# Two-layer graph kernel on 8 cores: fp32 probabilities for the last two blocks, flag computed last, steps placed anew

## The chip, the cores and the metric

One Trainium2 chip, 8 cores. Every core runs the same program on its own 512 output nodes (the inputs are rotated so that a core's own nodes come first). The time is in device microseconds of the slowest core. Nothing is exchanged between cores.

## The reference

x is 4096 x 128, adj is 4096 x 4096, all fp32.

```
h   = relu(layernorm(x))
agg = adj @ h
msg = relu(agg @ W_msg.T + b_msg)
x1  = x + GRU(msg, h)                       # r, z by sigmoid, candidate by tanh
h1  = relu(layernorm(x1))
cos = beta * (h1 @ h1.T) / (|h1| |h1|.T + 1e-7)
P   = softmax(cos + (1 - adj) * -1e9, axis=1)
out = x1 + P @ h1
```

## The kernel before

A core needs the first layer for all 4096 nodes and the second for its own 512. The nodes are 32 tiles of 128, grouped in nine blocks: seven of four tiles and, at the end, two of two tiles (blocks 7 and 8, tiles 28 to 31).

The long loop reads adj.T in 64 loads of 1 MB, each cut in two pieces of 128 x 1024. A piece serves TensorE (PE) in one of two ways. A *whole* piece goes in as fp32 (line 1119). A *split* piece is first turned into an fp16 high part by ScalarE (ACT, line 510) and an fp16 low part by VectorE (DVE, line 729), and PE then makes three fp16 products of it (lines 1122 to 1124). `WHOLE_LOADS` names the whole loads of each group of eight.

Time is counted in *slots*. 256 slots are units of that loop (a unit is half a piece); a block of four tiles ends every 32 slots. Each engine runs through the slots in order and at each one emits the steps that a table places there: `STEP` for blocks 0 to 6, `PRE_STEP` for block 7, `LAST_STEP` for block 8, as offsets from the block's end. A slot is an order within one engine's queue, not a time; between engines only semaphores count.

When a block's sum is done it passes through a chain over three engines. ACT makes the message (line 518), PE the gate products (line 1129), ACT the gates, DVE reset part, argument, kept part, candidate's part and gate (lines 771 to 800), PE turns the result (`turn_gru`, line 1088), DVE adds it to x (`residual`, line 812) and takes the layer norm's statistics, ACT centres (line 543) and takes norms, PE turns the keys (line 1088), ACT and DVE make their fp16 high and low parts (lines 556, 884), and DVE takes inverse roots by a chain of twelve small steps (`inverse`, lines 842 to 860).

Each of the 32 tiles then goes through the second layer:

- `logits`: three fp16 products on PE (lines 1212 to 1214)
- `add_mask`: DVE adds the adjacency mask (line 916)
- `probs`: ACT takes the exponential twice, to fp16 and to fp32 (lines 584, 585)
- `probs_low`: DVE takes the fp16 remainder (line 931)
- `add_up`: DVE adds the fp32 probabilities to a running sum (line 925), for tiles below `SUMMED`
- `weigh`: PE multiplies them with the values, 12 fp16 products of 128 columns (lines 1227 to 1230); for tiles from `SUMMED` on, and for the running sum, PE adds the denominators with products of one column (line 1219)

The values are split in fp16 high and low parts too (lines 578, 894). After the last aggregation only the chain of blocks 7 and 8 and the last tiles remain; PE has extra products there whose results are not used (`LATE_FILL`, line 1258), and others at the start (`EARLY_FILL`, line 1088).

At the end, a flag tells whether the 1e-7 in the denominator counts. DVE takes the worst inverse norm (`worst_of_nodes`), PE turns it, DVE makes the flag (`choose_path`, lines 879, 880), and every engine reads the flag and jumps over a long general path that isn't run with these inputs:

```
pe.wait_ge(s_flag, 1)
...
with pe.If(pe.value_load(flag[0:1, 0:1]) > 0):
```

SP stores the output, reads the flag and waits for the store:

```
sp.wait_ge(s_o, 1)
sp.dma_start(out, o_sb[:, :, :]).then_inc(s_out, 16)
sp.wait_ge(s_flag, 1)
```

## Time and profile before

| | |
|---|---|
| Time, median of 3 runs | 336.16 us |
| Fastest of the 3 | 335.36 us |
| Profiled execution's own time | 336.32 us |
| Its span (slowest core, core 0) | 334.8 us |
| Spans of the other cores | 331.6 to 334.4 us |
| PE, DVE, ACT busy | 314.9, 283.7, 207.3 us |

The profile is of core 0. Times in the rows are us from the start of the span unless marked ns. The profiled execution took 1.5 us more than its span. A DVE or ACT instruction overlaps its predecessor a little, so the distance from start to start is less than its duration; a matmul's record holds its latency, so for PE the distance between starts is the cost in a stream. An fp32 product stands as two records.

### The profile page before, as it was taken

What the parts mean: (1) busy time and instruction counts of PE and PEld (TensorE: products, weight loads), DVE (VectorE), ACT (ScalarE), POOL (GpSimd) and SP (SyncE); (2) the same over time, 40 slices, a digit from 0 to 9 for tenths busy, and PEclk for the clock granted to TensorE, in tenths of its full rate; (3) what the DMA queues carried; (4) which work ended last, traced back from release to release, by engine and by line L of the source; (5) the groups of instructions that cost most, each with busy time, mean ns of one, the idle gap of its engine ahead of it and who ended that gap; (6) DMA issues with size and microseconds to landing.
All of it is one profiled execution on the core that took longest, in us unless ns stands there. A gap on an engine that the chain in (4) does not pass through costs nothing.

```text
span 334.8 us, 6413 instructions; the slowest of 8 cores (331.6 to 334.8 us)
## 1 busy us (share of the span) xinstructions
PE 314.9 (94%) x1735; PEld 181.8 (54%) x1735; DVE 283.7 (85%) x609; ACT 207.3 (62%) x390; POOL 1.2 (0%) x9
## 2 busy tenths in 40 slices
PE   3979999999999999999999999999999999998774
PEld 3745554444444554544445445444454678877763
DVE  3586969786989899889988998899889998888944
ACT  2634543455956884688568865887497747456531
POOL 1000000000000000000000000000000000000000
PEclk9999999999999999999999999999999999999898
DMA  6999888687993789768995899499948980300001
GB/s 157 257 343 342 272 301 253 241 277 256 256 350 144 249 276 333 275 219 266 321 326 197 258 311 347 169 292 311 351 144 291 312 288 4 126 1 3 2 0 37
DMA packets 11413, 76.66 MB, mean 229 GB/s; under 512 B 1520, under 2 KB 1648, under 8 KB 2416
## 3 DMA queue, kind: packets, MB, share of 16 engines
q1 hardware_dynamic: 10944, 76.16, 69.3%
q8 instruction: 16, 0.26, 0.3%
q14 instruction: 21, 0.17, 0.2%
q10 hardware_dynamic: 432, 0.07, 0.1%
HBM read 75.96 MB, written 0.26 MB: 228 GB/s over the span
## 4 chain that ended last, share of the span: by engine, by line
PE 78%; DVE 7%; issue 5%; DMA 4%; ACT 3%; DVEq 1%; SPq 0%; ACTq 0%
PE ps L1119 23%; PE ps L1129 11%; PE ps L1122 9%; PE ps L1124 9%; PE ps L1123 9%; DMA xs<-x_nodes 4%; PE ps L1088 3%; PE ps L1258 2%; PE ps L1212 2%; PE ps L1227 2%; PE ps L1214 2%; PE ps L1213 2%; PE ps L1230 2%; PE ps L1229 2%; PE ps L1148 1%
## 5 line engine op out<-in xcount | busy, mean ns | idle before, releaser
L729 DVE SCALAR_TENSOR_TENSOR split_lo<-adj_ring,split_hi 128x1024 f16<-128x1024 f32 x76 | 91.0, 1217 | 0.6 <-ACT split_hi L510 0.6
L1119 PE MATMUL ps<-adj_ring,h_then_message_parts 128*128 128x512 f32 (+1 forms) x216 | 88.7, 546 | 0.6 <-DVE h_then_message_parts L713 0.6
L510 ACT ACTIVATE split_hi<-adj_ring 128x1024 f16<-128x1024 f32 x76 | 75.2, 1042 | 0.0
L1123 PE MATMUL ps<-split_lo,message_parts_hi 128*128 128x512 f16 (+1 forms) x172 | 60.9, 354 | 0.0
L1124 PE MATMUL ps<-split_hi,message_parts_lo 128*128 128x512 f16 (+1 forms) x172 | 60.9, 354 | 0.0
L1122 PE MATMUL ps<-split_hi,message_parts_hi 128*128 128x512 f16 (+1 forms) x172 | 60.9, 354 | 0.0
L1119 PEld LDWEIGHTS ps<-adj_ring,h_then_message_parts 128*128 128x128 f32 x216 | 39.6, 190 | 31.1 <-issue 28.1
L584 ACT ACTIVATE p_hi<-p,p_bias 128x512 f16<-128x512 f32 x32 | 22.9, 716 | 17.5 <-DVE p L916 17.5
L1123 PEld LDWEIGHTS ps<-split_lo,message_parts_hi 128*128 128x128 f16 x172 | 16.8, 98 | 19.1 <-issue 8.3
L1122 PEld LDWEIGHTS ps<-split_hi,message_parts_hi 128*128 128x128 f16 x172 | 16.8, 98 | 16.6 <-issue 6.0
L916 DVE SCALAR_TENSOR_TENSOR p<-ps,keys_part_of_logits,mask_ring 128x512 f32<-128x512 f32 x32 | 23.9, 746 | 2.1 <-PE ps L1214 1.2
L1124 PEld LDWEIGHTS ps<-split_hi,message_parts_lo 128*128 128x128 f16 x172 | 16.8, 98 | 16.0
L1129 PE MATMUL ps<-msgT,wT 128*128 128x512 f32 (+1 forms) x54 | 23.7, 548 | 1.3 <-ACT zT L530 1.3
L1227 PE MATMUL ps<-xs,p_hi 128*128 128x128 f16 x128 | 23.1, 219 | 0.8 <-DVE p_lo L931 0.8
L1129 PE MATMUL ps<-hT_then_keys,wT 128*128 128x512 f32 (+1 forms) x54 | 23.4, 545 | 0.0
L1230 PE MATMUL ps<-xs,p_lo 128*128 128x128 f16 x128 | 23.1, 219 | 0.0
L1229 PE MATMUL ps<-xs,p_hi 128*128 128x128 f16 x128 | 23.1, 219 | 0.0
L585 ACT ACTIVATE p<-p,p_bias 128x512 f32<-128x512 f32 x32 | 22.6, 707 | 0.0
L931 DVE TENSOR_TENSOR p_lo<-p,p_hi 128x512 f16<-128x512 f32 x32 | 21.9, 684 | 0.3 <-ACT p L585 0.3
L534 ACT ACTIVATE nT<-tT,bias 128x512 f32<-128x512 f32 (+1 forms) x9 | 6.1, 675 | 23.6 <-DVE tT L778 23.6
L925 DVE TENSOR_TENSOR p_sum<-p_sum,p 128x512 f32<-128x512 f32 x28 | 19.1, 684 | 0.0
L543 ACT ACTIVATE z<-x_rest,mean_neg 128x128 f32<-128x128 f32 x28 | 9.1, 391 | 15.8 <-DVE mean_neg L833 15.8
(128 smaller groups left out, 442.5 us busy)
## 6 DMA issues: line engine op xcount, KB each, us to landing
adj_ring<-adj_t SPq DMA_DIRECT2D x62, 1024.0 KB, 9.8
mask_ring<-adj_t SPq DMA_DIRECT2D x8, 1024.0 KB, 7.3
xs<-x_nodes SPq DMA_DIRECT2D x2, 512.0 KB, 10.5
xs<-x_nodes SPq DMA_DIRECT2D x1, 768.0 KB, 15.9
wT<-weights_t SPq DMA_DIRECT2D x1, 384.0 KB, 27.1
xs<-x_nodes SPq DMA_DIRECT2D x1, 256.0 KB, 3.6
out_nodes<-x_rest SPq DMA_DIRECT2D x1, 256.0 KB, 2.5
message_weights_by_rows<-weights_t ACTq DMA_DIRECT2D x1, 64.0 KB, 3.8
```

Of the source, the lines that this page charges most:

```text
L510: nc.scalar.activation(split_hi[:, split_buffer(n), :], piece(n), ACT.Copy, scale=A_SCALE).then_inc(s_hi, 1)
L584: nc.scalar.activation(p_hi[:, t % PB, :], p32[:, t % PB, :], ACT.Exp, bias=p_bias[:, :], scale=NEG)
L729: nc.vector.scalar_tensor_tensor(out=split_lo[:, split_buffer(n), :], in0=piece(n), scalar=A_SCALE, in1=split_hi[:, split_buffer(n), :], o ...
L916: nc.vector.scalar_tensor_tensor(out=p32[:, t % PB, :], in0=LOG[t % 2], scalar=part[:, t:t + 1], in1=masks(g)[:, t % Q, :], op0=ALU.mult, ...
L1119: last = nc.tensor.matmul(sums, lhsT=u0[:, j, :], rhs=piece(n)[:, part], start=j == 0, stop=j == NT - 1)
L1122: nc.tensor.matmul(sums, lhsT=u0_hi[:, j, :], rhs=hi, start=j == 0, stop=False)
L1123: nc.tensor.matmul(sums, lhsT=u0_hi[:, j, :], rhs=lo, start=False, stop=False)
L1124: last = nc.tensor.matmul(sums, lhsT=u0_lo[:, j, :], rhs=hi, start=False, stop=j == NT - 1)
L1129: return nc.tensor.matmul(dst, lhsT=wT[:, w, :], rhs=rhs, start=start, stop=stop, skip_group_check=True)
L1227: nc.tensor.matmul(sums, lhsT=block_cols(hi, r), rhs=vals_hi[:, t, :], start=t == 0 and r == 0, stop=False, skip_group_check=True)
L1229: nc.tensor.matmul(sums, lhsT=block_cols(hi, r), rhs=vals_lo[:, t, :], start=False, stop=False, skip_group_check=True)
L1230: last = nc.tensor.matmul(sums, lhsT=block_cols(lo, r), rhs=vals_hi[:, t, :], start=False, stop=final, skip_group_check=True)
```

## The change

1. For tiles from `WHOLE_FROM` = 28 on (blocks 7 and 8) ACT takes one exponential, to fp32, instead of two; `probs_low`, the high and the low part of the values fall away; the values are written as fp32 into `xs`; `weigh` makes four fp32 products of 128 columns and, for the denominators, four fp32 products of one column.
2. `SUMMED` goes from 28 to 25: tiles 25 to 27 have their denominators made on PE from the fp16 parts, and `add_up` is left out for them.
3. The lengths and inverse norms of block 8 and `worst_of_nodes` come behind the last `add_mask`; PE's turn of the worst norm stands ahead of the last `weigh`; `choose_path` comes behind the output.
4. All places are chosen anew: the three step tables, `SUM` 6 to 8, `WEIGH` 14 to 17, `WHOLE_LOADS`, `EARLY_FILL`, `LATE_FILL`.

```diff
-WHOLE_LOADS = ((), (0, 1, 3, 5, 6), (3, 5), (3, 5), (3, 5), (3, 5), (3, 5), (3, 5, 6))
+WHOLE_LOADS = ((3,), (0, 1, 3, 5, 6), (3, 5), (3, 5), (2, 5, 6), (3, 5), (2, 5), (2, 5, 6))
...
 STEP = {
-    "msgT": 0, "r, z and hn products": 2, "r, z and hn": 4, "in product": 4, "reset part": 2, "kept part": 8,
-    "candidate's argument": 7, "candidate": 7, "gate": 8, "gru turned": 9, "residual": 9, "norms": 14,
-    "values high": 32, "keys turned": 14, "keys high": 16, "keys low": 13, "values low": 30, "norms kept": 24,
-    "h parts": -1, "centred": 13, "candidate's part": 8, "statistics": 9, "aggregated": 9, "means": 9, "inverse": 13,
-    "inverse's end": 14, "lengths": 15, "values": 28,
+    "msgT": 1, "r, z and hn products": 1, "r, z and hn": 5, "in product": 3, "reset part": 3, "kept part": 7,
+    "candidate's argument": 4, "candidate": 6, "gate": 7, "gru turned": 9, "residual": 9, "norms": 14,
+    "values high": 28, "keys turned": 15, "keys high": 21, "keys low": 14, "values low": 31, "norms kept": 28,
+    "h parts": -4, "centred": 14, "candidate's part": 7, "statistics": 9, "aggregated": 9, "means": 9, "inverse": 12,
+    "inverse's end": 15, "lengths": 15, "values": 27,
 }
...
 LAST_STEP = {
-    "msgT": 6, "r, z and hn products": 14, "r, z and hn": 15, "in product": 18, "reset part": 13, "kept part": 14,
-    "candidate's argument": 15, "candidate": 20, "gate": 19, "gru turned": 27, "residual": 20, "norms": 31,
-    "values high": 45, "keys turned": 32, "keys high": 40, "keys low": 38, "values low": 45, "norms kept": 41,
-    "h parts": 14, "centred": 27, "candidate's part": 19, "statistics": 20, "aggregated": 20, "means": 20,
-    "inverse": 29, "inverse's end": 40, "lengths": 41, "values": 43,
+    "msgT": 10, "r, z and hn products": 12, "r, z and hn": 15, "in product": 19, "reset part": 14, "kept part": 14,
+    "candidate's argument": 14, "candidate": 18, "gate": 17, "gru turned": 26, "residual": 18, "norms": 35,
+    "values high": 41, "keys turned": 30, "keys high": 37, "keys low": 34, "values low": 57, "norms kept": 42,
+    "h parts": 7, "centred": 27, "candidate's part": 17, "statistics": 20, "aggregated": 21, "means": 22,
+    "inverse": 34, "inverse's end": 36, "lengths": 42, "values": 40,
 }
-EARLY_FILL, FILL_AFTER = (14, 7, 6), (0,)
-LATE_FILL = ((22, 56), (28, 68), (37, 10), (50, 24), (69, 60))
+EARLY_FILL, FILL_AFTER = (11, 13, 9), (0,)
+LATE_FILL = ((25, 2), (30, 48), (58, 24), (61, 24), (63, 36), (68, 60))
...
-ADD, EXP, SUM, LOW, WEIGH = 1, 6, 6, 6, 14
+ADD, EXP, SUM, LOW, WEIGH = 1, 6, 8, 6, 17
 SPACING, TAIL_SPACING = 8, 4
-SUMMED = NT - R
+SUMMED = 25
+WHOLE_FROM = TILE0[NB - 2]
...
-            nc.scalar.activation(p_hi[:, t % PB, :], p32[:, t % PB, :], ACT.Exp, bias=p_bias[:, :], scale=NEG)
+            if t < WHOLE_FROM:
+                nc.scalar.activation(p_hi[:, t % PB, :], p32[:, t % PB, :], ACT.Exp, bias=p_bias[:, :], scale=NEG)
...
+            dve.wait_ge(s_inv, (INVERSE - 1) * (g + 1))
...
-            if s == FLAG_SLOT:
-                worst_of_nodes()
-            if s == FLAG_SLOT + 5:
-                choose_path()
             if s in ADD_AT:
                 add_mask(ADD_AT[s])
-            if s in LOW_AT:
+                if ADD_AT[s] == NT - 1:
+                    norms_high(NB - 1)
+                    keep_norms(NB - 1)
+                    worst_of_nodes()
+            if s in LOW_AT and LOW_AT[s] < WHOLE_FROM:
...
         output(s_pv, s_o)
+        choose_path()
...
+        def add_whole(t, probs):
+
+            for r in range(R):
+                last = nc.tensor.matmul(block_cols(OUT, r), lhsT=block_cols(probs, r), rhs=xs[:, t, :], start=False,
+                                        stop=t == NT - 1, skip_group_check=True)
+            return last
...
             if t >= SUMMED:
-                add_to_denominators(hi, ones16, False, False)
-                last = add_to_denominators(lo, ones16, False, t == NT - 1)
+                if t < WHOLE_FROM:
+                    add_to_denominators(hi, ones16, False, False)
+                    add_to_denominators(lo, ones16, False, False)
+                else:
+                    last = add_to_denominators(p32[:, t % PB, :], ones, False, t == NT - 1)
...
-            add_weighted(t, hi, lo).then_inc(s_pv, 1)
+            if t < WHOLE_FROM:
+                add_weighted(t, hi, lo).then_inc(s_pv, 1)
+            else:
+                add_whole(t, p32[:, t % PB, :]).then_inc(s_pv, 1)
...
-            if s == FLAG_SLOT + 2:
-                pe.wait_ge(s_worst, 1)
-                pe.wait_ge(s_t, NB)
-                turn(block_cols(GA, 0), m_rep[:, 0, :]).then_inc(s_worst_ps, 1)
             if s in WEIGH_AT:
+                if WEIGH_AT[s] == NT - 1:
+                    pe.wait_ge(s_worst, 1)
+                    pe.wait_ge(s_t, NB)
+                    turn(block_cols(GA, 0), m_rep[:, 0, :]).then_inc(s_worst_ps, 1)
                 weigh(WEIGH_AT[s])
```

## Rows read from the trace of the kernel before

**Rows 1.** Stretch of core 0: length, busy PE, PEld, DVE, ACT, POOL; granted clock, DMA.

```profile
180.00:200.00 20.00, 20.00 (x94) 9.88 (x93) 19.98 (x27) 15.23 (x22) 0.00 (x0) 1.00 0.94 302
```

**Rows 2.** PE in order of time: the turn of block 3's GRU.

```profile
170.76 0.63 PE L1088 MATMUL ps<-ident,gT 128*128 128x128 f32 x4 [0.17 <-issue]
```

**Rows 3.** DVE in order of time, around the same turn.

```profile
169.71 0.69 DVE L800 TENSOR_TENSOR gT<-dT,tT 128x512 f32<-128x512 f32 x1 [0.17 <-DVE tT L789]
170.32 0.68 DVE L931 TENSOR_TENSOR p_lo<-p,p_hi 128x512 f16<-128x512 f32 x1
170.92 0.69 DVE L925 TENSOR_TENSOR p_sum<-p_sum,p 128x512 f32<-128x512 f32 x1
171.57 0.69 DVE L812 SCALAR_TENSOR_TENSOR x_rest<-ps,xs 128x512 f32<-128x512 f32 x1
```

**Rows 4.** DVE in order of time: tile 27's addition, block 8's gate, tile 31's addition.

```profile
305.66 0.75 DVE L916 SCALAR_TENSOR_TENSOR p<-ps,keys_part_of_logits,mask_ring 128x512 f32<-128x512 f32 x1 [0.27 <-PE ps L1230]
...
313.26 0.42 DVE L800 TENSOR_TENSOR gT<-dT,tT 128x256 f32<-128x256 f32 x1 [0.17 <-DVE tT L789]
...
326.18 0.75 DVE L916 SCALAR_TENSOR_TENSOR p<-ps,keys_part_of_logits,mask_ring 128x512 f32<-128x512 f32 x1 [0.17 <-issue]
```

**Rows 5.** ACT in order of time: block 8 centred, tile 31's first exponential.

```profile
316.55 0.69 ACT L543 ACTIVATE z<-x_rest,mean_neg 128x128 f32<-128x128 f32 x2 [0.49 <-DVE mean_neg L833]
...
327.07 0.72 ACT L584 ACTIVATE p_hi<-p,p_bias 128x512 f16<-128x512 f32 x1 [0.60 <-DVE p L916]
```

**Rows 6.** PE of core 0 in order of time, from the second late fill on.

```profile
314.29 5.59 PE L1258 MATMUL ps<-q_hi 128*128 128x128 f16 x68
319.71 1.00 PE L1219 MATMUL ps<-ones,p_sum 128*128 128x1 f32 x8
320.58 0.24 PE L1219 MATMUL ps<-ones,p_hi 128*128 128x1 f16 x4
...
321.45 0.39 PE L1088 MATMUL ps<-ident,z 128*128 128x128 f32 x2
...
323.10 0.38 PE L1212 MATMUL ps<-q_hi,hT_then_keys 128*128 128x512 f16 x1
...
326.26 0.30 PE L1088 MATMUL ps<-ident,own_max_repeated 128*128 128x128 f32 x1 [1.70 <-DVE own_max_repeated L875]
...
330.23 0.22 PE L1230 MATMUL ps<-xs,p_lo 128*128 128x128 f16 x1
```

**Rows 7.** PE of core 3 in order of time: the same fill.

```profile
314.51 3.96 PE L1258 MATMUL ps<-q_hi 128*128 128x128 f16 x68
```

**Rows 8.** Stretch of core 0 within that fill, columns as in Rows 1.

```profile
316.00:318.00 2.00, 2.00 (x22) 2.00 (x20) 1.83 (x5) 1.36 (x7) 0.00 (x0) 0.50 0.00 0
```

**Rows 9.** The end by instruction: flag, store, PE's read and jump (cores 0, 1), ACT's jump.

```profile
L880 DVE TENSOR_SCALAR eps_counts_flag<-worst_norm_inv x1: 154/154/154, 328.2 to 328.2; 128x1 int32<-128x1 f32 x1
331.76 0.34 SPq L449 DMA_DIRECT2D out_nodes<-x_rest  x1
L1327 PEldq TENSOR_LOAD <-eps_counts_flag x1: 484/484/484, 329.6 to 329.6; - x1
L1327 PEldq COMPARE_BRANCH  x1: 3852/3852/3852, 330.3 to 330.3; - x1
L1327 PEldq COMPARE_BRANCH  x1: 3377/3377/3377, 327.2 to 327.2; - x1
L648 ACTq COMPARE_BRANCH  x1: 54/54/54, 328.9 to 328.9; - x1
```

**Rows 10.** Chain in time: four fp32 128-column products, one fp16 512-column product, four whole units.

```profile
23.44 0.89 PE ps L1148 x8
75.87 0.22 PE ps L1122
249.83 3.43 PE ps L1119 x8
```

**Rows 11.** Groups by form: count, busy us, mean ns, idle before.

```profile
L729 DVE SCALAR_TENSOR_TENSOR split_lo<-adj_ring,split_hi 128x1024 f16<-128x1024 f32 x76 | 91.0, 1217 | 0.6 <-ACT split_hi L510 0.6
```

More of the change, by code:

```diff
@@ L48 @@
+    "candidate's argument": 4, "candidate": 6, "gate": 7, "gru turned": 9, "residual": 9, "norms": 14,
+    "values high": 28, "keys turned": 15, "keys high": 21, "keys low": 14, "values low": 31, "norms kept": 28,
+    "h parts": -4, "centred": 14, "candidate's part": 7, "statistics": 9, "aggregated": 9, "means": 9, "inverse": 12,
+    "inverse's end": 15, "lengths": 15, "values": 27,
 }
 QUERY_STEP = {
-    "h1 normalised": 23, "queries turned": 24, "queries high": 24, "queries low": 25,
+    "h1 normalised": 24, "queries turned": 24, "queries high": 25, "queries low": 25,
@@ L51 @@
 }
 PRE_STEP = {
-    "msgT": 8, "r, z and hn products": 6, "r, z and hn": 12, "in product": 8, "reset part": 9, "kept part": 9,
-    "candidate's argument": 9, "candidate": 12, "gate": 10, "gru turned": 11, "residual": 12, "norms": 19,
-    "values high": 39, "keys turned": 20, "keys high": 19, "keys low": 21, "values low": 40, "norms kept": 35,
-    "h parts": 4, "centred": 19, "candidate's part": 10, "statistics": 12, "aggregated": 13, "means": 13,
-    "inverse": 18, "inverse's end": 26, "lengths": 29, "values": 33,
+    "msgT": 5, "r, z and hn products": 4, "r, z and hn": 10, "in product": 6, "reset part": 8, "kept part": 8,
@@ L58 @@
+    "candidate's argument": 8, "candidate": 12, "gate": 9, "gru turned": 11, "residual": 11, "norms": 21,
+    "values high": 31, "keys turned": 22, "keys high": 22, "keys low": 22, "values low": 56, "norms kept": 44,
+    "h parts": 4, "centred": 18, "candidate's part": 8, "statistics": 12, "aggregated": 13, "means": 13,
+    "inverse": 17, "inverse's end": 26, "lengths": 36, "values": 31,
 }
 LAST_STEP = {
-    "msgT": 6, "r, z and hn products": 14, "r, z and hn": 15, "in product": 18, "reset part": 13, "kept part": 14,
@@ L570, in values @@
             if o:
-                act.wait_ge(s_vl, o)
+                act.wait_ge(s_vl, min(o, block_of(WHOLE_FROM)))
             for r in range(BLOCKS[o]):
-                last = nc.scalar.activation(h1[:, r, :], z1[:, r, :], ACT.Copy, scale=h_scale[:, r:r + 1])
+                value = h1[:, r, :] if TILE0[o] < WHOLE_FROM else xs[:, TILE0[o] + r, :]
+                last = nc.scalar.activation(value, z1[:, r, :], ACT.Copy, scale=h_scale[:, r:r + 1])
             last.then_inc(s_h1, 1)
@@ L631, in _ @@
                 values(AT["values"][s])
-            if s in AT["values high"]:
+            if s in AT["values high"] and TILE0[AT["values high"][s]] < WHOLE_FROM:
                 values_high(AT["values high"][s])
@@ L1011, in _ @@
                 queries_low()
-            if s in AT["lengths"]:
+            if s in AT["lengths"] and AT["lengths"][s] < NB - 1:
                 norms_high(AT["lengths"][s])
-            if s in AT["norms kept"]:
+            if s in AT["norms kept"] and AT["norms kept"][s] < NB - 1:
                 keep_norms(AT["norms kept"][s])
-            if s in AT["values low"]:
+            if s in AT["values low"] and TILE0[AT["values low"][s]] < WHOLE_FROM:
                 values_low(AT["values low"][s])
@@ L1079, in _ @@
                 general_logits(t)
-                general_probs_low(t)
+                if t < WHOLE_FROM:
+                    general_probs_low(t)
             dve.wait_ge(s_gpv, NT)
@@ L1320, in general_weigh @@
         def general_weigh(t):
[L1321 to L1325 removed]
+            if t < WHOLE_FROM:
+                pe.wait_ge(s_glo, t + 1)
+                add_to_denominators(p_hi[:, 0, :], ones16, t == 0, False)
+                add_to_denominators(p_lo[:, 0, :], ones16, False, False)
+                add_weighted(t, p_hi[:, 0, :], p_lo[:, 0, :]).then_inc(s_gpv, 1)
+            else:
+                pe.wait_ge(s_gp, t + 1)
+                add_to_denominators(p32[:, 0, :], ones, False, t == NT - 1)
+                add_whole(t, p32[:, 0, :]).then_inc(s_gpv, 1)
         with pe.If(pe.value_load(flag[0:1, 0:1]) > 0):
```

22 lines of the change are left out of this document (12 added, 10 removed).

## Prediction

> **What bounds the kernel now.** Three views, in this order. First the table of stretches: in the long loop, to about 298 us, PE is busy nearly all the time at a granted clock of 1.00. DVE is no cheaper there: from 180 to 200 us it was busy 19.98 of 20 us [rows 1]. Both engines are full, so the next thing to read is who waits for whom. PE in order of time shows one short wait per block, 0.17 us ahead of the turn of the GRU [rows 2] (the same 0.17 stands at blocks 1 to 4). DVE in order of time shows why: the gate starts at 169.71, PE's turn follows 1.05 us later, and DVE has no gap between the gate, a low part, a running sum and the residual [rows 2, 3]. So DVE sets the pace of a block and PE is 0.17 us faster: a microsecond lost on DVE in this loop is lost for good, a microsecond of PE nearly so.
>
> Third, the last 37 us, a chain through DVE, PE and ACT. DVE runs without pause to block 8's gate at 313.26 [rows 4]. ACT has block 8 centred at 317.24 (316.55 + 0.69) [rows 5], but PE turns its keys only at 321.45, since the second late fill, the denominators and a tile's products stand ahead in its queue [rows 6]. On core 0 the fill took 5.42 us from start to start, on core 3 3.8 [rows 6, 7]: core 0 had the lower clock level, 0.50, within it [rows 8]. The keys then lead to tile 30's products at 323.10, tile 31's addition at 326.18, PE's last product at 330.23 and the store at 331.76 [rows 4, 6, 9]. Span 334.8; the profiled execution took 336.32, the median 336.16, so I sum against 336.32 and take off 0.16 at the end.
>
> **The long loop.** *One whole load more.* The lists count 54 whole pieces where there were 52 (the first list changes nothing, its loads are whole anyway). Four whole units took 3.43 us; split they are 12 products of 0.22, 2.6. PE +0.85; DVE loses two low parts of 1.2 us [rows 10, 11], in the chunk of block 4 alone.
>
> *The gate's cover.* Before, DVE has a low part and a running sum between gate and residual, and they end just as PE's turn arrives (171.57) [rows 3]. With `SUM` at 8 the running sum moves behind the residual and behind a split piece's low part. The gate, PE's turn and its way back take as long as before, so 0.65 us (170.92 to 171.57) of DVE is uncovered in each block. `weigh`, which moves three slots later, only lets PE arrive at the turn earlier. What is queued behind DVE's wait is everything else of DVE's: statistics, low parts, additions; PE pays at the next turn. A second such wait may come: ACT's high part of the keys now stands behind two split pieces, and DVE's low part of it doesn't move. By ACT's and DVE's durations I make that 0 to 0.25 us per block and take 0.
>
> Where it counts: three intervals between turns (blocks 1 to 2, 2 to 3, 5 to 6) are paced by DVE and pay 0.65 each, 1.95. The interval from 3 to 4 has the extra whole load: DVE gains 2.4 there, PE needs 0.85 less the 0.17 it used to wait, +0.7. From 4 to 5 that gain is used up, 0. Sum **+2.6**. Bounds: +0.7 if DVE's wait is hidden, +4 with the second wait.
>
> *At no cost.* Six more early fill turns stand ahead of PE's waits for x; uncovered they are 0.7 (6 by 0.11 [rows 10]). SP's loads change order by one place and wait for ring space as before; POOL's queue is untouched.
>
> **The tail, at the clock of 1.00.** (a) Three running sums leave DVE's queue ahead of block 8's gate, 3 by 0.6 [rows 3]; with them go three waits of 0.27 to 0.30 at the additions of tiles 25 to 27 (one shown [rows 4]), as PE and ACT now run ahead. Gate about −2.5. (b) From the gate to the centred values +0.5: tile 29's addition moves in between the residual and the statistics. (c) Keys turned: of the late fills the four at 58 to 68 lie behind the last slot and never run; 50 products stay of 158. The 48 ahead of the keys take 2.7 us at 0.056 each [rows 7] and end about when the values come, at 315.3. The wait of 2.6 us on a core at full clock (4.2 on core 0 [rows 5, 6]) goes down to 0.2: −2.4. (d) The keys' low part now stands behind six steps of the inverse roots; from the keys' turn to tile 30's products 2.9 us instead of 1.65 [rows 6]: +1.25. (e) Tile 29's fp32 products stand between the products of tiles 30 and 31. Four fp32 products of 128 columns take 0.89 [rows 10], the eight records of the fp32 denominators 0.87 [rows 6]: 1.76 per tile, where fp16 takes 0.67 + 0.2. Tile 31's addition +0.45. (f) From tile 31's addition to PE's last product, before 4.05 [rows 4, 6]. One of two exponentials of 0.72 (0.6 of the path [rows 5]) and DVE's low part with its way (0.8) go, the fp32 products cost +0.9. But the worst norm is worked out behind that addition, and PE's turn of it stands ahead of the last `weigh`: PE waits about 0.4 longer than for the exponential. −0.2.
>
> Sum −2.5 + 0.5 − 2.4 + 1.25 + 0.45 − 0.2 = **−2.9**. The other savings (four exponentials, the low parts, the split values) lie beside this. A core that drops a clock level pays 1.6 us before (5.42 − 3.8). After, PE stands idle for some 2.3 us ahead of block 8's turn, where fills stood; I assume the slowest core again pays about 1.6. Bounds: 1.6 less if none falls, 1.6 more if it falls again in the fp32 products.
>
> **The end.** Before, the flag is made at 328.17, ahead of the output. PE reads it, and its jump over the general path took 3.85 us on core 0, 3.38 on core 1, beginning at 330.3 [rows 9]; it ended at 334.1, as the store landed. So the jump was hidden under the output and the store. After, `choose_path` stands behind the output: nothing queues behind it on DVE but DVE's own jump, yet PE, ACT and SP all wait for the flag. From the store's issue: flag +0.5 (its two steps), PE's read 0.5 and 0.15 to the jump, jump 3.4 to 3.85, drain and barrier 0.3: the span ends 4.85 to 5.3 us behind the issue of the store, against 3.0 before (331.76 to 334.78). **+2.2**, with 1.8 to 2.3 as its spread and 0 if the jump is short.
>
> ACT's jump took 0.054 us [rows 9], so a jump need not be long. The Trainium skill has a rule for either: Advanced Engine Details and Errata, Control Flow Timing, gives a compare-and-branch about 108 ns, by which this end would cost nothing and the sum be 336.0; Runtime: NRT & Kernel Launch, Instruction fetch mechanics, says that a taken branch to code not yet fetched waits for a fetch. PE's rows agree with the second.
>
> **The sum.** 336.3 + 2.6 − 2.9 + 2.2 = 338.2; on the median's footing **338.0 us**.
>
> **Rivals.** *A, the loop keeps PE's pace.* DVE's 0.65 is made up elsewhere, so the loop pays the whole load alone: 336.3 + 0.7 − 2.9 + 2.2 = 336.3. For it: PE's and DVE's paces differ by 0.17 only. Against: no gap on DVE to make it up from [rows 1, 3]. *B, the jump is short or begins earlier:* 336.3 + 2.6 − 2.9 = 336.0, with A 334.1, faster than before. For it: ACT's 0.054. Against: 3.4 and 3.85 on two cores. *C, DVE waits for the keys.* On ACT the keys' high part stands behind two pieces' high parts, and these wait for loads and split buffers. If DVE's low part of the keys then waits 1.3 us or more in each of six blocks, that is some 8 us: 346, slower by over 2%. It decides from about 0.9 us a block (6 by 0.9 more on 338). Against it: the pieces' buffers are free long before. *D, the tail alone counts:* the flag hidden, the loop at PE's pace and no clock drop, 332.5.
>
> **Chances.** Forecast 0.5 (336.8 to 339.8), A 0.2 (335 to 336.8), B 0.12 (334 to 336), C 0.05 (over 343), D 0.05, anything between forecast and C 0.08. The range leaves out C, most of D and a part of the last: 333.8 to 341. Two per cent, about what a measurement of this kernel can tell from no change, is 6.7 us, so the forecast, A and B all lie within it: faster 0.03, same 0.92, slower 0.05.
>
> **What would show it.** The loop: DVE idle ahead of the residual by about 0.6 in blocks 1 to 6, PE idle at the turn growing from 0.17, and the last aggregation at about 300.4 instead of 297.8. Right (c): the keys of block 8 turned within 0.5 us of the centred values. (f): PE's last `weigh` behind the turn of the worst norm. The end: PE's jump starting behind the store's issue and ending last. Wrong: a last aggregation at or before 298.5 (A), PE's jump under 1 us (B), a wait of DVE ahead of line 884 (C).

## The result, and the profile after

The changed kernel took 337.34 us (median of 6 runs, 336.95 to 337.75), the kernel before 335.36 us beside it: a ratio of 1.0057, 95% interval 1.004 to 1.0073. One of six executions of the kernel before took 379.67 us in a slower state of the chip and is left out of that, while the 336.16 that the forecast stood on is a median of three with it among them. The forecast was 338.0 on 336.16, a ratio of 1.0055. The total is right to 0.7 us, and that is luck: start and loop together came out 1.5 us cheaper than forecast, the tail gave 1.3 less, and the two errors cancel.

The stretches below are medians over the eight cores of one profiled execution each, from the starts of the instructions named (for the end, to the end of the span). Two rows are taken from the cores without a clock drop; what the drop adds is told below.

| stretch, us | before | after | change | forecast |
|---|---|---|---|---|
| start of the span to the first aggregation | 15.1 | 15.8 | +0.7 | 0 |
| first to last aggregation | 281.6 | 282.0 | +0.4 | +2.6 |
| last aggregation to block 8's gate | 15.5 | 13.9 | -1.6 | -2.5 |
| gate to the second centred tile | 3.6 | 4.2 | +0.6 | +0.5 |
| that to tile 31's addition, no drop | 7.7 | 7.1 | -0.6 | -0.7 |
| tile 31's addition to the store's issue, no drop | 5.6 | 5.6 | 0.0 | -0.2 |
| store's issue to the end of the span | 2.95 | 5.25 | +2.3 | +2.2 |

The changes add up to +1.8 us; the two medians differ by 2.0 (337.34 - 335.36). The two profiled executions differ by 1.0 only (337.35 us with a span of 335.8, and 336.32 with 334.8): the one of the kernel before was slower than the five that are counted.

**The start.** The first aggregation comes 0.7 us later, but that is given back at once. PE of core 5, before and then after, at its turn of the message weights and at the first and the fifth aggregation product:

```profile
9.24 0.45 PE L1088 MATMUL ps<-ident,message_weights_by_rows 128*128 128x128 f32 x1 [4.08 <-DVE message_weights_by_rows L704]
...
15.21 1.04 PE L1119 MATMUL ps<-mask_ring,h_then_message_parts 128*128 128x512 f32 x2
...
18.91 1.02 PE L1119 MATMUL ps<-mask_ring,h_then_message_parts 128*128 128x512 f32 x2
```

```profile
8.51 0.45 PE L1096 MATMUL ps<-ident,message_weights_by_rows 128*128 128x128 f32 x1 [3.95 <-DVE message_weights_by_rows L707]
...
14.80 1.10 PE L1127 MATMUL ps<-mask_ring,h_then_message_parts 128*128 128x512 f32 x2
...
18.18 1.02 PE L1127 MATMUL ps<-mask_ring,h_then_message_parts 128*128 128x512 f32 x2
```

From the turn of the weights it is 5.97 and 6.29 us to the first product, but 9.67 in both to the fifth. By the medians over the cores the 65th product comes 46.5 us behind that turn before and 46.7 after, and the last one 241.2 and 242.1 behind the 65th. Counted from there the loop costs +0.85.

**The loop.** DVE of core 0 in order of time (start, length, then in brackets the idle time before and who ended it), at the gates of blocks 2 and 3:

```profile
134.90 0.69 DVE L803 TENSOR_TENSOR gT<-dT,tT 128x512 f32<-128x512 f32 x1 [0.17 <-DVE tT L792]
135.51 0.69 DVE L935 TENSOR_TENSOR p_lo<-p,p_hi 128x512 f16<-128x512 f32 x1
136.76 0.69 DVE L815 SCALAR_TENSOR_TENSOR x_rest<-ps,xs 128x512 f32<-128x512 f32 x1 [0.56 <-PE ps L1096]
...
169.23 0.69 DVE L803 TENSOR_TENSOR gT<-dT,tT 128x512 f32<-128x512 f32 x1 [0.17 <-DVE tT L792]
169.84 1.22 DVE L732 SCALAR_TENSOR_TENSOR split_lo<-adj_ring,split_hi 128x1024 f16<-128x1024 f32 x1
170.97 0.69 DVE L935 TENSOR_TENSOR p_lo<-p,p_hi 128x512 f16<-128x512 f32 x1
171.58 0.69 DVE L815 SCALAR_TENSOR_TENSOR x_rest<-ps,xs 128x512 f32<-128x512 f32 x1
```

At block 2 the running sum of [rows 3] is gone and DVE waits 0.56 us, as forecast. At block 3 a split piece's low part has taken its place, and there is no wait. Blocks 1, 2 and 4 are like the first (0.56, 0.56, 0.79), blocks 3, 5 and 6 like the second. PE, core 0, at the turns of blocks 2 and 4, which answer to [rows 2]:

```profile
135.96 0.63 PE L1096 MATMUL ps<-ident,gT 128*128 128x128 f32 x4 [0.65 <-DVE gT L803]
...
204.85 0.60 PE L1096 MATMUL ps<-ident,gT 128*128 128x128 f32 x4
```

PE waits 0.65 at block 2, and at no turn of blocks 3 to 7: there PE sets the pace. Rival C's sign shows too, small: DVE waits for the keys (line 884 before, 888 now), by the medians 0.4 us in block 1, 0.5 in block 2 and under 0.1 in the others, where I took 0. DVE of core 0 in block 2:

```profile
146.23 0.69 DVE L888 SCALAR_TENSOR_TENSOR hT_then_keys<-ps,hT_then_keys 128x512 f16<-128x512 f32 x1 [0.45 <-ACT hT_then_keys L556]
```

**The tail.** DVE of core 5, one of the two cores whose granted clock stayed at 1.00 until after the last products. It answers to [rows 4]:

```profile
297.92 0.17 DVE L845 TENSOR_SCALAR ln_va<-n 128x2 f32<-128x2 f32 x1 [0.66 <-ACT rT L551]
...
308.54 0.75 DVE L920 SCALAR_TENSOR_TENSOR p<-ps,keys_part_of_logits,mask_ring 128x512 f32<-128x512 f32 x1 [0.25 <-PE ps L1238]
...
310.39 0.42 DVE L803 TENSOR_TENSOR gT<-dT,tT 128x256 f32<-128x256 f32 x1 [0.17 <-DVE tT L792]
```

The running sums are gone, but not the waits: 0.66 for ACT's squared sums is new, and two of 0.25 (shown) and 0.27 stay. Then PE of the same core, which answers to [rows 6]:

```profile
311.18 0.41 PE L1096 MATMUL ps<-ident,gT 128*128 128x128 f32 x2 [2.65 <-DVE gT L803]
...
312.29 2.84 PE L1283 MATMUL ps<-q_hi 128*128 128x128 f16 x48
315.21 0.41 PE L1096 MATMUL ps<-ident,z 128*128 128x128 f32 x2
...
318.11 0.38 PE L1220 MATMUL ps<-q_hi,hT_then_keys 128*128 128x512 f16 x1 [0.64 <-DVE hT_then_keys L888]
...
323.69 0.30 PE L1096 MATMUL ps<-ident,own_max_repeated 128*128 128x128 f32 x1
323.93 1.02 PE L1227 MATMUL ps<-ones,p 128*128 128x1 f32 x8
```

The keys are turned at 315.21, 0.26 us behind the centred values (314.26 + 0.69). From there to tile 30's products it takes 2.9 us, and the turn of the worst norm stands right ahead of the last tile's denominators.

**The clock.** The page's row of granted clock (40 slices, tenths) shows the drop in the tail:

```profile
PEclk9999999999999999999999999999999999999597
```

Between the gate and the store three cores had 0.50 (1.2 GHz) for 3.4 us before, and paid 1.64 us each, since it met the long fill. After, six cores had it, beginning between 311 and 314, at the gap of 2.65 us or just behind it: four for 3.4 us, paying 0.3 to 0.5, and two for 6.8 us, paying 1.65 (32.4 us from the last aggregation to the store, where core 5 took 30.72).

**The end.** Core 0, answering to [rows 9]: the store, then PE's jump, DVE's jump, and the drains, which are the engines' next instructions in the profile (count, then least, median and most ns, then when).

```profile
330.48 0.35 SPq L449 DMA_DIRECT2D out_nodes<-x_rest  x1
...
L1356 PEldq TENSOR_LOAD <-eps_counts_flag x1: 772/772/772, 331.0 to 331.0; - x1
L1356 PEldq COMPARE_BRANCH  x1: 3617/3617/3617, 331.8 to 331.8; - x1
...
L1075 DVEq COMPARE_BRANCH  x1: 72/72/72, 331.8 to 331.8; - x1
...
L1365 SPq DRAIN  x1: 7/7/7, 332.8 to 332.8; - x1
L1365 DVEq DRAIN  x1: 44/44/44, 335.4 to 335.4; - x1
L1365 PEldq DRAIN  x1: 73/73/73, 335.5 to 335.5; - x1
```

SP has seen the store land by 332.8. PE's jump ends at 335.4, and DVE, whose own jump is booked at 0.07, reaches its next instruction only at 335.4 as well. On the other cores DVE gets there between 1.2 us ahead of PE and 0.4 behind it.

### The profile page after: what moved, and what is told of

It reads as the page before. It is cut to its first block, busy times and chain, and to the rows that moved or that the text cites. A ratio compares the mean times of both kernels' runs of the same rounds, so it can differ in the third digit from the quotient of the medians.

```text
span 335.8 us, 6179 instructions; the slowest of 8 cores (332.5 to 335.8 us)
## 1 busy us (share of the span) xinstructions
PE 315.4 (94%) x1637; PEld 182.3 (54%) x1637; DVE 276.1 (82%) x598; ACT 201.2 (60%) x382; POOL 1.2 (0%) x9
## 4 chain that ended last, share of the span: by engine, by line
PE 85%; DVE 5%; issue 4%; ACT 3%; DMA 1%; DVEq 0%; ACTq 0%
PE ps L1127 27%; PE ps L1137 11%; PE ps L1130 9%; PE ps L1132 9%; PE ps L1131 9%; PE ps L1096 5%; PE ps L1156 2%; PE ps L1220 2%; PE ps L1222 2%; PE ps L1221 2%; PE ps L1235 2%; PE ps L1238 2%; PE ps L1237 2%; PE ps L1283 1%; DMA xs<-x_nodes 1%
## 5 line engine op out<-in xcount | busy, mean ns | idle before, releaser
L1127 PE MATMUL ps<-adj_ring,h_then_message_parts 128*128 128x512 f32 (+1 forms) x224 | 92.2, 549 | 0.6 <-DVE h_then_message_parts L716 0.6
L732 DVE SCALAR_TENSOR_TENSOR split_lo<-adj_ring,split_hi 128x1024 f16<-128x1024 f32 x74 | 89.1, 1218 | 0.3 <-ACT split_hi L510 0.3
L1131 PE MATMUL ps<-split_lo,message_parts_hi 128*128 128x512 f16 (+1 forms) x168 | 59.4, 354 | 0.0
L1130 PE MATMUL ps<-split_hi,message_parts_hi 128*128 128x512 f16 (+1 forms) x168 | 59.4, 354 | 0.0
L586 ACT ACTIVATE p_hi<-p,p_bias 128x512 f16<-128x512 f32 x28 | 20.0, 715 | 29.8 <-DVE p L920 29.8
L1132 PEld LDWEIGHTS ps<-split_hi,message_parts_lo 128*128 128x128 f16 x168 | 16.4, 98 | 15.5
L1238 PE MATMUL ps<-xs,p_lo 128*128 128x128 f16 x112 | 20.7, 222 | 0.0
L1237 PE MATMUL ps<-xs,p_hi 128*128 128x128 f16 x112 | 20.7, 222 | 0.0
L1235 PE MATMUL ps<-xs,p_hi 128*128 128x128 f16 x112 | 20.7, 222 | 0.0
L935 DVE TENSOR_TENSOR p_lo<-p,p_hi 128x512 f16<-128x512 f32 x28 | 19.2, 685 | 0.0
L907 DVE SCALAR_TENSOR_TENSOR mask_ring<-mask_ring,one_less_own_max 128x2048 f32<-128x2048 f32 x8 | 18.3, 2284 | 0.0
L929 DVE TENSOR_TENSOR p_sum<-p_sum,p 128x512 f32<-128x512 f32 x25 | 17.1, 685 | 0.0
## 6 DMA issues: line engine op xcount, KB each, us to landing
xs<-x_nodes SPq DMA_DIRECT2D x1, 768.0 KB, 15.8
```

The source lines that it names most:

```text
L732: nc.vector.scalar_tensor_tensor(out=split_lo[:, split_buffer(n), :], in0=piece(n), scalar=A_SCALE, in1=split_hi[:, split_buffer(n), :], o ...
L1127: last = nc.tensor.matmul(sums, lhsT=u0[:, j, :], rhs=piece(n)[:, part], start=j == 0, stop=j == NT - 1)
L1130: nc.tensor.matmul(sums, lhsT=u0_hi[:, j, :], rhs=hi, start=j == 0, stop=False)
L1131: nc.tensor.matmul(sums, lhsT=u0_hi[:, j, :], rhs=lo, start=False, stop=False)
L1132: last = nc.tensor.matmul(sums, lhsT=u0_lo[:, j, :], rhs=hi, start=False, stop=j == NT - 1)
L1235: nc.tensor.matmul(sums, lhsT=block_cols(hi, r), rhs=vals_hi[:, t, :], start=t == 0 and r == 0, stop=False, skip_group_check=True)
```

## The experiments

All ratios are to the kernel before, on the same chip. The expectations number a block by the chunk that is summed beside it, one higher than the block in the turn, which this text uses: their 4, 6 and 7 are blocks 3, 5 and 6 here. Their 54 and 52 "whole loads" are pieces, two to a load.

**1. The flag ahead of the output.**

```diff
+        choose_path()
         dve.wait_ge(s_dps, 1)
         output(s_pv, s_o)
-        choose_path()
```

> The changed kernel with one edit: the two steps that make the flag stand ahead of the output on DVE's queue instead of behind it. Theory (the end costs what the traces show, 5.25 us from the store's issue to the end of the span against 3.0 before, because PE's jump of 3.4 to 3.9 us begins only when the output is done): the jump starts with PE's last product, ends before the store has landed, and the span ends about 3.0 us behind the store's issue; the time falls by 2.2 us, to about 335.1 (0.999 of the kernel before). Rival 1 (the flag on DVE's queue now delays the output, since it waits for PE's turn of the worst norm): the reciprocal of the denominators starts 0.3 us or more later and the gain is 1.9 or less. Rival 2 (something else holds the end, not the jump): the span still ends about 5 us behind the store's issue, and the time stays at 337.3 (1.0057).

Measured: 335.27 us, 0.9993 (0.9975 to 1.0011). The span ends 2.84 us behind the store's issue, and PE's jump begins before it:

```profile
L1356 PEldq COMPARE_BRANCH  x1: 3932/3932/3932, 326.6 to 326.6; - x1
...
328.51 0.34 SPq L449 DMA_DIRECT2D out_nodes<-x_rest  x1
```

The time from tile 31's addition to the store stays 5.59, so the flag delays nothing. The end's +2.3 is the flag's place and nothing else.

**2. What makes the jump long.**

```diff
-            for t in range(NT):
+            for t in range(2):
                 general_product(t)
...
-            for t in range(NT):
+            for t in range(2):
                 if t % Q == 0:
```

> The changed kernel with the general path, which these inputs don't take, cut to two tiles instead of 32 on PE and on DVE (on inputs that need it this kernel wouldn't compute them). Nothing that runs is changed but the distance of the two jumps over that path. Theory (the jump is long because it leads to code that lies far off and isn't in the engine's store yet, as the 16 KB instruction fetches at the end suggest): PE's jump takes 0.05 to 0.5 us instead of 3.4 to 3.9, DVE's drain follows its jump within 0.5 us instead of 2.8 to 3.6, the span ends about 2.9 us behind the store's issue, as SP's wait for the store is then last, and the time falls by 2.3 us to 335.0 (0.9985). Rival 1 (a jump that is taken costs PE and DVE the same whatever its distance): 3.4 to 3.9 and 2.8 stay, 337.3 (1.0057). Rival 2 (part of each): jumps of 1 to 2.5 us, 335.5 to 336.5.

Measured: 334.94 us, 0.9970 (0.9949 to 0.9991), as the theory said.

```profile
L1356 PEldq COMPARE_BRANCH  x1: 356/356/356, 329.2 to 329.2; - x1
...
L1075 DVEq COMPARE_BRANCH  x1: 72/72/72, 329.2 to 329.2; - x1
...
L1365 DVEq DRAIN  x1: 60/60/60, 329.7 to 329.7; - x1
```

The jump's length goes with the code it leads over: 3.62 us over 32 tiles (3.34 to 3.94 on the eight cores), 0.36 over two on every core, and DVE is at its drain 0.5 us behind its jump instead of 3.6. The span ends 2.58 us behind the store's issue. In the Trainium skill, Runtime: NRT & Kernel Launch, Instruction fetch mechanics says that a taken branch to a page that isn't loaded waits for a fetch; these rows agree. What the runs show is the length; that fetching takes the time is argued. The Trainium skill's Advanced Engine Details and Errata, Control Flow Timing, gives about 108 ns for a compare-and-branch; PE's rows are 356 to 3932 ns, and the measurement decides.

**3. The running sum's place alone, on the kernel before.**

```diff
-ADD, EXP, SUM, LOW, WEIGH = 1, 6, 6, 6, 14
+ADD, EXP, SUM, LOW, WEIGH = 1, 6, 8, 6, 14
```

> The kernel before with one edit: the running sum stands two slots later (SUM 8 instead of 6). Theory of the forecast (the running sum covers the way of the gate through PE, a microsecond lost on DVE in the loop is lost for good): with the lists of whole loads of before, no split piece's low part stands between gate and residual, so DVE waits 0.55 to 0.8 us ahead of the residual in each of blocks 1 to 6 and PE pays at the turns of blocks 2 to 6: five times 0.6, +3.0 us, 339.2 (1.009). Rival (DVE makes it up elsewhere, PE sets the pace): DVE waits, but PE's idle time at the turns stays at 0.2, and the time grows by 0.5 us or less (1.0015 or less). In both the tail changes by under 0.5 us.

Measured: 338.44 us, 1.0085 (1.0059 to 1.0110). First to last aggregation 284.9 us, +3.3. DVE and PE of core 0 at block 3:

```profile
170.21 0.69 DVE L800 TENSOR_TENSOR gT<-dT,tT 128x512 f32<-128x512 f32 x1 [0.17 <-DVE tT L789]
170.82 0.68 DVE L931 TENSOR_TENSOR p_lo<-p,p_hi 128x512 f16<-128x512 f32 x1
172.07 0.69 DVE L812 SCALAR_TENSOR_TENSOR x_rest<-ps,xs 128x512 f32<-128x512 f32 x1 [0.57 <-PE ps L1088]
```

```profile
171.27 0.63 PE L1088 MATMUL ps<-ident,gT 128*128 128x128 f32 x4 [0.77 <-DVE gT L800]
```

The forecast's mechanism is shown: gate to residual takes 1.86 us as before, with 0.57 of it uncovered, and PE waits 0.77 or 0.78 at the turns of blocks 1 to 5 and 0.72 at block 6.

**4. The lists of whole loads alone, on the kernel before.**

```diff
-WHOLE_LOADS = ((), (0, 1, 3, 5, 6), (3, 5), (3, 5), (3, 5), (3, 5), (3, 5), (3, 5, 6))
+WHOLE_LOADS = ((3,), (0, 1, 3, 5, 6), (3, 5), (3, 5), (2, 5, 6), (3, 5), (2, 5), (2, 5, 6))
```

> The kernel before with one edit: the lists of whole loads of the changed kernel (54 whole loads instead of 52, and in blocks 4, 6 and 7 one at place 2 where 3 was). Theory now: PE gets 0.85 us more work, DVE 2.4 us less, and with the third load whole in block 4 PE no longer waits at the turns of blocks 4 to 6 (0.17, 0.17 and 0.53 us before): the loop from the first to the last aggregation grows by 0.85 - 0.7 = about 0.2 us, the time stays within 0.3 us (1.000 to 1.001). Forecast (the interval that holds the extra load pays 0.85 less 0.17, nothing is gained later): +0.7 us (1.002). Rival (the split piece at place 3 that now stands between gate and residual in blocks 4, 6 and 7, 1.22 us of DVE on top of the running sum, makes the residual late and PE waits for it): over +1 us (1.003 or more).

Measured: 348.36 us, 1.0391 (1.0361 to 1.0421). Theory and forecast missed by 12 us; the rival's "over 1 us" holds the number, but not by its reason. DVE of core 1 ahead of block 3's gate:

```profile
166.53 0.68 DVE L778 TENSOR_TENSOR tT<-ps,tT 128x512 f32<-128x512 f32 x1
169.15 1.23 DVE L729 SCALAR_TENSOR_TENSOR split_lo<-adj_ring,split_hi 128x1024 f16<-128x1024 f32 x1 [1.93 <-ACT split_hi L510]
```

and PE of the same core at the turn behind it:

```profile
172.81 1.08 PE L1088 MATMUL ps<-ident,gT 128*128 128x128 f32 x4 [2.71 <-DVE gT L800]
```

With the old places the low part of the newly split piece stands not behind the gate but between the candidate's argument and the gate. ACT makes its high part only behind the candidate, which itself waited for that argument; DVE therefore sits 1.93 us ahead of it, and PE 2.71 us at the turn. Blocks 5 and 6 have the same wait of DVE, and PE waits 3.06 and 2.75 there: with block 3 that is 7.7 us more than before, of the loop's 13.5. Behind each of the three waits the granted clock falls to 0.50 for 3.4 us (172.6, 247.7 and 285.2 on core 1). Core 4 shows two of these drops less than core 1, and its loop is 2.7 us shorter, so a drop costs some 1.4 us here. The extra whole load adds 0.85. So the low part is a cover or a block according to its side of the gate, and lists and places belong together.

**5. The old lists in the changed kernel.** The diff of 4, taken back in the kernel after.

> The changed kernel with one edit: the lists of whole loads of before (52 whole loads, those at places 3 and 5 in every block from 2 to 6). Theory now (the new lists put a split piece's low part between gate and residual in blocks 4, 6 and 7, and that is why the forecast's 0.65 us a block didn't reach PE there): DVE waits about 0.55 us ahead of the residual in blocks 2 to 7, PE's idle time at each turn is 0.6 to 0.8 us, and the loop from first to last aggregation takes 284 to 285 us as with SUM 8 alone in the kernel before (284.9), against 282.1: the time grows by 2 to 3 us, to 339.5 (1.012). Theory of the forecast (place and list don't matter for the cover, only the whole load counts): the time falls by 0.7 us, to 336.6 (1.003). Rival (the other steps' new places need the new lists, as the lists alone cost 12.6 us with the old places): 5 us or more (over 1.02).

Measured: 338.27 us, 1.0087 (1.0058 to 1.0116); first to last aggregation 284.2 us. DVE waits 0.56 us ahead of the residuals of blocks 1 to 6 (0.39 at block 4). The stretch grew as the theory said (284 to 285); the time grew by 1.0 only, since the gate comes 0.33 us earlier behind the last aggregation, and no core here took more than 30.91 from the last aggregation to the store. Median of the time from gate to gate, us:

```text
gate to gate       1-2    2-3    3-4    4-5    5-6
before            34.43  34.15  34.14  34.50  34.17
after             35.01  34.33  34.31  34.37  34.45
3, SUM 8 alone    35.03  34.75  34.75  34.75  34.77
5, old lists      35.01  35.10  34.73  34.73  34.73
6, SUM back       35.01  34.33  34.31  34.53  35.06
```

From block 2 on the lists save 0.3 to 0.8 us a block; without them the loop costs +2.6 against before. That this is the forecast's figure is chance: the forecast's 2.6 holds 0.7 for a whole load that this kernel doesn't have.

**6. The running sum back in its place in the changed kernel.**

```diff
-ADD, EXP, SUM, LOW, WEIGH = 1, 6, 8, 6, 17
+ADD, EXP, SUM, LOW, WEIGH = 1, 6, 6, 6, 17
```

> The changed kernel with one edit: the running sum goes back two slots (SUM 6 instead of 8). Theory now (in blocks 4, 6 and 7 of the changed kernel the low part of a split piece, 1.22 us, stands between gate and residual as cover, so that only the turn at the start of block 3 paid, 0.65 us of PE's idle time): DVE's waits of 0.56 to 0.79 us ahead of the residual in blocks 2, 3 and 5 go, PE's idle time at that turn falls to 0.2, the loop from first to last aggregation falls from 282.1 to about 281.6 and the time by 0.5 us (1.004 of the kernel before). Theory of the forecast (every block pays 0.65 of DVE's, three intervals reach PE): the loop falls by 2 us and the time to 335.4 (1.000). Rival (the running sum in its old place comes on top of the low part in blocks 4, 6 and 7, and delays what is queued behind): no gain or a loss of up to 1 us (1.006 to 1.009).

Measured: 337.38 us, 1.0068 (1.0039 to 1.0096), no gain; first to last aggregation 283.1, and from the 65th product on 0.84 us more than in the changed kernel. Even the interval from 1 to 2 keeps its 35.01: DVE no longer waits ahead of block 2's residual, but then waits longer for ACT's keys, 1.01 us where the changed kernel has 0.45.

```profile
146.57 0.69 DVE L888 SCALAR_TENSOR_TENSOR hT_then_keys<-ps,hT_then_keys 128x512 f16<-128x512 f32 x1 [1.01 <-ACT hT_then_keys L556]
```

This is the wait of rival C, smaller: 0.64 to 1.01 us in four blocks, where the rival had 1.3 in six. From block 4 on the sum comes on top of the low part, and the last two intervals grow. My theory of a 0.5 us gain fell, and so did the forecast's of 2.

**7. Three running sums back ahead of the gate** (on 6).

```diff
-SUMMED = 25
+SUMMED = 28
```

> The changed kernel with two edits: SUM 6 as in the run above, and SUMMED 28 instead of 25, so that three running sums (tiles 25 to 27) stand ahead of block 8's gate on DVE again and PE leaves out 24 small fp16 denominators. To be compared with the run above, which differs by SUMMED alone. Forecast (three sums and three waits): block 8's gate comes 2.5 us later behind the last aggregation, and the time grows by 2.5 (about 1.011 to 1.012 of the kernel before). Theory now (three sums by 0.6 are 1.8; of the waits only part was saved, since after the change DVE waits 0.66 us for ACT's squared sums and 0.25 and 0.27 elsewhere, which the sums would fill again): gate 1.3 to 1.6 us later, time +1.3 to 1.6 (1.008 to 1.009). Rival (the gate isn't on the path to the end, PE's fill and queue are): gate later, but keys of block 8 turned at the same time, and the time within 0.3 us of the run above.

Measured: 341.59 us, 1.0185 (1.0158 to 1.0211), some 4 us over experiment 6. The gate comes 15.32 us behind the last aggregation instead of 13.86: +1.46, as the theory from the two traces said and not 2.5. Most of the rest is the clock, which the theory's 1.3 to 1.6 us for the whole had left out. PE's gap ahead of block 8's turn grows from 2.65 us,

```profile
314.65 0.66 PE L1096 MATMUL ps<-ident,gT 128*128 128x128 f32 x2 [4.73 <-DVE gT L803]
```

all eight cores have 0.50 behind it, and the slowest needs 35.57 us from the last aggregation to the store instead of 32.07.

**8. The gap filled.**

```diff
-LATE_FILL = ((25, 2), (30, 48), (58, 24), (61, 24), (63, 36), (68, 60))
+LATE_FILL = ((25, 42), (30, 48), (58, 24), (61, 24), (63, 36), (68, 60))
```

> The changed kernel with one edit: 42 filling products instead of 2 ahead of block 8's turn of the GRU, where PE stands idle for 2.65 us on every core (40 by 0.056 us are 2.2 us, so they should end before the gate does). Theory (this gap lets the granted clock fall to 0.5 on six of eight cores, for 3.4 us on four of them and 6.8 us on two, and costs these 0.4 and 1.6 us from the last aggregation to the store's issue: 31.0 to 31.25 and 32.4 against 30.75 on the two cores without it): no core drops in the tail, all take 30.7 to 30.9 there, and the slowest core gains about 1.0 us: 336.3 (1.003 of the kernel before). Rival 1 (the drop comes from something else, for instance the waits ahead of the tiles' products or the fp32 products): the clock falls as often as now and the time stays at 337.3 (1.0057). Rival 2 (the fill delays the turn): the turn of block 8 comes later than 0.8 us behind the start of the gate, and the time grows by up to 0.5.

Measured: 337.25 us, 1.0044 (1.0026 to 1.0063), which cannot be told from 1.0057: the gain of 1.0 that the theory gave didn't come. The drop at the gap is gone from all cores, as the theory said, and six of eight take 30.73 or 30.74 us to the store. Two fell to 0.50 later, at 327.8 and 326.4, within the last products, and paid 0.55 and 1.46; the one at 326.4 is the slowest core (336.0). What brings these later drops isn't shown. The turn isn't delayed.

**9. The end in fp16 again.** The split values of the last two blocks are made at the places of before (39 and 40, 45 and 45).

```diff
-WHOLE_FROM = TILE0[NB - 2]
+WHOLE_FROM = NT
...
-    "values high": 31, ... "values low": 56,
+    "values high": 39, ... "values low": 40,
...
-    "values high": 41, ... "values low": 57,
+    "values high": 45, ... "values low": 45,
```

> The changed kernel with the last two blocks' probabilities and values split into two fp16 parts again (the threshold lies behind the last tile; the split values of the last two blocks are made in the slots that the kernel before used); all else as changed, the denominators from tile 25 on by fp16 products. Forecast's terms for the fp32 end, taken back: tile 31's addition 0.45 earlier (1.76 us of fp32 products per tile become 0.87), from that addition to PE's last product +0.5 (one exponential 0.6 and DVE's low part 0.8 come back, 0.9 of fp32 products go): together 0 to +0.1 us, 337.3 to 337.4 (1.0057 to 1.006). Rival 1 (four exponentials, four low parts and the split values on DVE and ACT are on the path, since the tail is a chain through both): +1 us or more (1.009 or more). Rival 2 (PE is the longer one in the tail, fp32 products cost more than the splits): -0.5 us or better (1.004 or less).

Measured: 339.78 us, 1.0130 (1.0107 to 1.0153), 2.4 us over the changed kernel, where the forecast's terms gave 0 to 0.1. Tile 31's addition comes 0.91 us earlier behind the centred values (forecast 0.45) but the centred values 0.48 later, and from the addition to the store it takes 6.28 us on two cores and 7.6 on the six with a clock drop there, against 5.59. PE (core 3) waits for DVE's low part of the values:

```profile
325.00 0.24 PE L1227 MATMUL ps<-ones,p_hi 128*128 128x1 f16 x4 [3.28 <-DVE xs L898]
```

So in these places the path waits for the split values; that the exponentials cost it nothing isn't shown. In the span this is 0.6 us (slowest cores 336.0 to 336.8 against 335.4 to 336.2). The other 1.8 lie outside it: time less span is 3.4 us in each of the six runs, 1.5 to 1.65 in every other kernel. Why, stays open.

**10. The worst norm's turn behind the last products.**

```diff
+                weigh(WEIGH_AT[s])
                 if WEIGH_AT[s] == NT - 1:
...
-                weigh(WEIGH_AT[s])
```

> The changed kernel with one edit: PE's turn of the worst norm stands behind the last tile's products instead of ahead of them (the flag stays behind the output). Theory (term (f), the turn costs PE 0.4 us ahead of the last tile): from the last addition to the store's issue 5.2 us instead of 5.59, and the time falls by 0.4 to 336.9 (1.0045). Rival 1 (the exponential is what the last tile waits for, the turn only fills the wait): 5.59 stays, and the time stays at 337.3. Rival 2 (the flag now comes later, since PE's turn follows the products and DVE's reduction stands behind the output anyway): from the store's issue to the end of the span over 5.5 us, and the time grows.

Measured: 336.97 us, 1.0036 (1.0014 to 1.0059). From the addition to the store 5.10 us instead of 5.59 on the cores without a drop there, and what PE now waits for ahead of the last tile is the exponential (core 0):

```profile
324.42 0.80 PE L1227 MATMUL ps<-ones,p 128*128 128x1 f32 x6 [0.23 <-ACT p L587]
```

The turn costs 0.49. In the time this is 0.4 us, within the intervals.

**11. Flag and fill together.** The diffs of 1 and 8.

> The changed kernel with the two edits that were measured one by one: the flag ahead of the output, and 42 instead of 2 filling products ahead of block 8's turn of the GRU. Theory (the two don't touch: the end gives back 2.35 us, the span ending 2.85 us behind the store's issue; the fill keeps PE at 1.00 through the gap of 2.65 us, and takes most cores from 31.2 to 30.73 from the last aggregation to the store's issue, but one or two cores may then drop in the last products instead, as two of eight did): 0.9993 - 0.0013 = 0.998 of the kernel before, 334.6 to 334.9 us. Rival (the clock's drop at the end, on whichever core has it, always sets the slowest core): no gain from the fill, 0.9993.

Measured: 334.74 us, 0.9966 (0.9946 to 0.9986). In the profiled execution all eight cores take 30.74 to 30.82 us to the store. That is 0.5 us under the flag alone (1), and the intervals overlap; what is clear of noise is the flag's part.

**12. And the norms ahead of the last addition.** As 11, with ten more filling products ahead of tile 30's products and

```diff
-LATE_FILL = ((25, 42), (30, 48),
+LATE_FILL = ((25, 42), (30, 48), (35, 10),
...
-                add_mask(ADD_AT[s])
                 if ADD_AT[s] == NT - 1:
                     norms_high(NB - 1)
                     keep_norms(NB - 1)
                     worst_of_nodes()
+                add_mask(ADD_AT[s])
```

> As the run above with two more edits: the last norms and the worst norm are worked out ahead of the last addition on DVE, in the 1.13 us in which it waits for PE's products of tile 31, instead of behind it; and 10 filling products stand ahead of tile 30's products, where PE waits 0.64 us for the keys' low part. Theory (term (f) of the forecast: PE's turn of the worst norm, which stands ahead of the last tile's products, made these wait until 1.35 us behind the end of nothing else; without it they start 0.2 us behind the exponential): the last tile's products start about 0.4 us earlier, from the last addition to the store's issue 5.2 us instead of 5.59; the time falls by 0.4 against the run above, 334.2 (0.9965). Rival 1 (the four small steps don't fit into DVE's wait and delay the last addition by 0.3 us or more): no gain. Rival 2 (PE isn't idle ahead of the last tile but reaches it late): no gain.

Measured: 333.71 us, 0.9930 (0.9904 to 0.9955), by 0.7% faster than the kernel before. The turn no longer stands in a wait, and the denominators follow the products of tile 30 (PE, core 0):

```profile
324.39 1.14 PE L1245 MATMUL ps<-xs,p 128*128 128x128 f32 x8
325.36 0.27 PE L1096 MATMUL ps<-ident,own_max_repeated 128*128 128x128 f32 x1
325.47 0.99 PE L1227 MATMUL ps<-ones,p 128*128 128x1 f32 x8
```

The addition comes 0.05 later and the store 0.49 earlier behind it. The gain over 11, 1.0 us by the medians, is more than that; the intervals overlap, and the ten products weren't tried alone, so I don't explain the rest.

## Why the prediction was right in sum and wrong in two terms

**The loop, +2.6 forecast, +0.85 measured from the 65th product on: wrong.** The step that failed is the pricing of the lists: I counted one more whole load (+0.7 from turn 3 to 4) and the gate's cover apart, and took it that every block loses its cover. The new lists put a split piece's low part into that place in blocks 3, 5 and 6 (after, core 0), and with the old lists the same kernel's loop costs +2.6 (5). Of the three intervals that were to pay 0.65 each, 1 to 2 paid 0.58, 2 to 3 0.18 and 5 to 6 0.28, and 3 to 4, with the extra load, paid 0.17 for +0.7. The mechanism itself, 0.57 us of uncovered DVE that reaches PE, is shown by 3. That DVE's idle time is fixed by this wait alone fell with 6: where it is covered, DVE waits for the keys instead. By its own test (a last aggregation by 298.5; core 0 had 298.08) rival A, +0.7, was the better figure for the loop. Its reason, that DVE makes its wait up elsewhere, isn't what happened: in three blocks of six the wait is covered in its place.

**At no cost, the early fills: right as far as shown.** From PE's turn of the weights to the first aggregation it takes 5.8 to 6.1 us (medians) in the three kernels with the old early fills, 6.4 to 7.0 in the eleven with the new: about the 0.7 that I gave as their uncovered price. But to the 65th product it is 46.4 to 46.8 in the three and 46.4 to 47.0 in the eleven, so little or nothing is left of it. No run changed the fills alone.

**(a) The gate, -2.5, measured -1.6: wrong.** Three sums by 0.6 would be 1.8, and putting them back cost 1.46 (7), as they then stand in waits. That all three waits go with the sums was the step that failed: DVE is early and waits for ACT and PE (0.66, 0.27, 0.25).

**(b) to (e): right.** Gate to centred values +0.5 (+0.6 measured); keys turned 0.26 us behind their values; 2.9 us on to tile 30's products (318.11 - 315.21 = 2.9); tile 31's addition 3.56 behind tile 30's products, where before it was 3.08, +0.48 for 0.45.

**(f) -0.2, measured -0.05 to PE's last product (4.05 to 4.00 us) and 0.0 to the store.** The turn's share was right (0.4 forecast, 0.49 in 10).

**The clock: right that the slowest core pays 1.6 before and after** (in the profiled executions). Six cores drop at the gap of 2.65 us, and with it filled no core drops there (8, 11).

**The end, +2.2, measured +2.3: right**, and its cause is shown twice, by moving the flag (1) and by shortening the jump (2). That DVE's jump can hold the end as long as PE's, I had missed: by core 0's rows, PE's alone shortened would have left the end where it is (not tried).

## What to carry to other kernels

A wait is covered by whatever happens to stand in it: when an order is chosen anew, list what stands between producer and consumer in every block, not in one, and on which side of the producer each piece falls. Count a conditional jump over much code as a wait of microseconds for each engine that takes it, and begin it while something else is still running. An idle stretch of PE can cost more than itself: behind the gap of 2.65 us the clock took another 0.3 to 1.7 us on six cores of eight. And a removed wait can reappear at the next late partner, as the keys' did (6).

## What the runs showed of the hardware

A jump's cost lies where the profile doesn't always book it: PE's COMPARE_BRANCH is 3.62 us long, DVE's 0.07, and DVE still reaches its next instruction 3.6 us later (core 0, after). Reading the flag takes 0.47 to 0.82 us per engine.

Behind PE's gap ahead of block 8's turn the granted clock fell to 0.50 on all eight cores where the gap was 4.73 us (7), on four to seven of eight in the six kernels where it was 2.65, on three at 2.31 (5), and on none in the three kernels where it was some 0.4 (8, 11, 12). At 0.92 it fell on three cores in the kernel before and on none in 3 and 4. These are single executions.

Lists that leave PE 0.85 us more work and DVE 2.4 us less cost 12.7 us (348.36 - 335.65) by one operation on the wrong side of three gates, with the clock drops behind. And one variant of the program spent 1.8 us more outside its span than all others.
